# Longer scan chunks, reordered output products and early count loads in a graph kernel

## What was changed

The 25 chunks of 125 columns become 17: one of 100 columns, fifteen of 191, one of 160. The scan's loops on DVE, SP and ACT, which went two chunks at a time, are written out. The scans' buffers are laid out anew in the arena (inputs first), `flag`, `sign` and `limit` go into the arena, and the gathered rows `agg` move from the arena's start to behind the first layer's node values, so that the count slots at the start are free earlier. In the first node stage PE does a step's output products before the next step's transposes; the output products then wait for DVE's first read of the step before instead of its end. SP issues the count loads of the first two blocks before the layer: for the first layer after the last features of the first node stage, for the second after the first layer's last blocks, without waiting for the last node results.

```diff
-SJ = 125
-SCHUNKS = COLS // SJ
+SJ = 191
+SFIRST, SLAST = 100, 160
+SSIZES = [SFIRST] + [SJ] * 15 + [SLAST]
+SSTARTS = [sum(SSIZES[:g]) for g in range(len(SSIZES))]
+SCHUNKS = len(SSIZES)
...
-        scan_out = areas(0, 2, SJ * D, SJ, D)
         INLEN = (SJ + 1) * ROW
-        scan_in = areas(SCAN, 2, INLEN, INLEN)
-        agg = area(0, W, D)
+        scan_in = areas(0, 2, INLEN, INLEN)
+        scan_out = areas(2 * INLEN, 2, SJ * D, SJ, D)
+        flag, sign, limit = areas(2 * INLEN + 2 * SJ * D, 3, SJ, SJ)
         half = [areas(HZ * P // 2 * 2 * h, 2, HZ * P // 2, HZ, P, dt=BF16) for h in range(2)]
         ys = [area(12544 + 9408 * k, W, YW, dt=BF16) for k in range(2)]
+        agg = area(12544 + 9408, W, D)
...
-            def scan_load(g, h, i):
-                if not at_start(g):
+            def scan_load(g, h):
+                at, n = SSTARTS[g], SSIZES[g]
+                if g >= 2:
                     sp.wait_ge(c_scan, g - 1)
...
+                sp.dma_start(scan_in[h][:, ROW:(n + 1) * ROW],
+                             edge_view(by_src, 1)[:, at * ROW:(at + n) * ROW]).then_inc(c_in[h], 16)
-            paired(sp, SCHUNKS, scan_load)
+            for g in range(SCHUNKS):
+                scan_load(g, g % 2)
...
             def counts_in(q, b, h):
-                if not at_start(b):
-                    sp.wait_ge(r_built, b + (q * BLOCKS - 1))
+                early = 2 * (b == 0) if at_start(b) else 0
+                if q or not at_start(b):
+                    sp.wait_ge(r_built, b + (q * BLOCKS - 1 + early // 2))
                 sp.dma_start(dst_row[h], dst_rows[bass.ds(b, 1), :].to_broadcast([P, P])).then_inc(r_row[h], 16)
                 for z in range(2):
-                    if not at_start(b):
-                        sp.wait_ge(r_half, b * 2 + (2 * q * BLOCKS - 3 + z))
+                    if q or not at_start(b):
+                        sp.wait_ge(r_half, b * 2 + (2 * q * BLOCKS - 3 + early + z))
                     sp.dma_start(half[h][z].rearrange("p k i -> p (k i)"),
                                  counts[z][bass.ds(b * P, P), :]).then_inc(r_in[h][z], 16)
...
-                blocks_with_nodes(sp, lambda b, h: counts_in(q, b, h), nodes_in)
+                blocks_with_nodes(sp, lambda b, h: None if at_start(b) else counts_in(q, b, h), nodes_in)
+                if not q:
+                    for b in range(2):
+                        counts_in(1, b, b)
                 for h in range(2):
                     sp.wait_ge(r_put[h], 16 * (q + 1) * B_HALF[h])
                 load(LATE, 1, LATE // 2)
...
             sp.wait_ge(m_cat, STEPS)
             sp.wait_ge(p_row, 16)
+            for b in range(2):
+                counts_in(0, b, b)
             for q in range(2):
-                sp.wait_ge(m_done, (q + 1) * STEPS)
                 layer(q)
...
-            nc.tensor.transpose(ps_turn[0:D, P:2 * P], scan_out[0][:, SJ - 1, :], ident[:, :]).then_inc(k_turned, 1)
+            nc.tensor.transpose(ps_turn[0:D, P:2 * P], scan_out[0][:, SLAST - 1, :], ident[:, :]).then_inc(k_turned, 1)
...
                     elif not (isinstance(g, int) and g == 0):
-                        pe.wait_ge(m_done, g)
+                        pe.wait_ge(m_chain, g * 13 - 12)
...
                 def body(g, h, i):
+                    outputs(g)
                     turn_features(g + 1, 1 - h)
-                    outputs(g)
                     hidden(g + 1)
...
-                        before_it = none if isinstance(g, int) and g == 0 else scan_out[1 - h][:, SJ - 1, at:at + 1]
-                        op = V.tensor_tensor_scan(scan_out[h][:, :, at], ctl[:, :], e[:, 1:SJ + 1, f],
+                        before_it = scan_out[1 - h][:, SSIZES[g - 1] - 1, at:at + 1] if g else none
+                        op = V.tensor_tensor_scan(scan_out[h][:, 0:n, at], ctl[:, 0:n], e[:, 1:n + 1, f],
                                                   before_it, op0, op1)
                 op.then_inc(c_scan, 1)
-            paired(dve, SCHUNKS, scan)
+            for g in range(SCHUNKS):
+                scan(g, g % 2)
```

More of the change, by code:

```diff
@@ L68 @@
 EPS = 1e-5
+assert sum(SSIZES) == COLS
 assert E % P == 0 and SUPER % 2 and SCHUNKS % 2 and STEPS * SW == W and RT % 2 == 0
@@ L184, in areas @@
             return [area(at + k * step, *shape, dt=dt) for k in range(n)]
-        SCAN = 2 * SJ * D
         col_i = area(35300, P * 2, dt=I32)
@@ L228, in build @@
         assert at <= BIGW
-        scan_out = areas(0, 2, SJ * D, SJ, D)
         INLEN = (SJ + 1) * ROW
-        scan_in = areas(SCAN, 2, INLEN, INLEN)
-        agg = area(0, W, D)
+        scan_in = areas(0, 2, INLEN, INLEN)
+        scan_out = areas(2 * INLEN, 2, SJ * D, SJ, D)
+        flag, sign, limit = areas(2 * INLEN + 2 * SJ * D, 3, SJ, SJ)
+        assert 2 * INLEN + 2 * SJ * D + 3 * SJ <= BIGW - W * D
         half = [areas(HZ * P // 2 * 2 * h, 2, HZ * P // 2, HZ, P, dt=BF16) for h in range(2)]
         ys = [area(12544 + 9408 * k, W, YW, dt=BF16) for k in range(2)]
+        agg = area(12544 + 9408, W, D)
         at = 12544 + 2 * 9408
@@ L263, in build @@
         high = pair("high", [P, W], F16)
-        flag = sb("flag", [P, SJ])
-        sign = sb("sign", [P, SJ])
-        limit = sb("limit", [P, SJ])
         whole_c = sb("whole_c", [P, SCHUNKS])
@@ L462, in _ @@
                 :, COLS - 1, A:A + 1]).then_inc(c_next, 16)
-            def scan_load(g, h, i):
-                if not at_start(g):
+            def scan_load(g, h):
+                at, n = SSTARTS[g], SSIZES[g]
+                if g >= 2:
                     sp.wait_ge(c_scan, g - 1)
                 sp.dma_start(scan_in[h][:, 0:ROW],
-                             edge_view(by_src)[:, bass.ds(g * (SJ * ROW), ROW)]).then_inc(c_in[h], 16)
-                sp.dma_start(scan_in[h][:, ROW:INLEN],
-                             edge_view(by_src, 1)[:, bass.ds(g * (SJ * ROW), SJ * ROW)]).then_inc(c_in[h], 16)
-            paired(sp, SCHUNKS, scan_load)
+                             edge_view(by_src)[:, at * ROW:(at + 1) * ROW]).then_inc(c_in[h], 16)
+                sp.dma_start(scan_in[h][:, ROW:(n + 1) * ROW],
+                             edge_view(by_src, 1)[:, at * ROW:(at + n) * ROW]).then_inc(c_in[h], 16)
+            for g in range(SCHUNKS):
+                scan_load(g, g % 2)
             def node_load(mode):
@@ L700, in _, with scan_store @@
             nc.scalar.activation(root[:, :], last[:, :], ACT.Sqrt).then_inc(n_root, 1)
-            def scan_store(g, h, i):
+            def scan_store(g, h):
+                at, n = SSTARTS[g], SSIZES[g]
                 act.wait_ge(c_scan, g + 1)
-                act.dma_start(edge_view(running)[:, bass.ds(g * (SJ * D), SJ * D)],
-                              scan_out[h].rearrange("p j f -> p (j f)")).then_inc(c_out[h], 16)
-            paired(act, SCHUNKS, scan_store)
+                act.dma_start(edge_view(running)[:, at * D:(at + n) * D],
+                              scan_out[h][:, 0:n, :].rearrange("p j f -> p (j f)")).then_inc(c_out[h], 16)
+            for g in range(SCHUNKS):
+                scan_store(g, g % 2)
             def node_step(mode):
@@ L1250, in _, with scan @@
                                         ALU.mult, ALU.add))
-            def scan(g, h, i):
-                dve.wait_ge(c_in[h], i * 32 + 32)
-                if not (isinstance(g, int) and g == 0):
+            def scan(g, h):
+                n = SSIZES[g]
+                dve.wait_ge(c_in[h], g // 2 * 32 + 32)
+                if g:
                     dve.wait_ge(c_scan, g)
                 e = scan_in[h].rearrange("p (j f) -> p j f", f=ROW)
-                V.tensor_tensor(flag[:, :], e[:, 1:SJ + 1, A], e[:, 0:SJ, A], ALU.is_equal).then_inc(c_flag, 1)
+                V.tensor_tensor(flag[:, 0:n], e[:, 1:n + 1, A], e[:, 0:n, A], ALU.is_equal).then_inc(c_flag, 1)
                 dve.wait_ge(c_flag, g * 3 + 1)
-                V.tensor_reduce(whole_c[:, bass.ds(g, 1)], flag[:, :], AX, ALU.min)
-                V.tensor_scalar(sign[:, :], flag[:, :], 2.0, -1.0, ALU.mult, ALU.add).then_inc(c_flag, 1)
-                if isinstance(g, int) and g == 0:
+                V.tensor_reduce(whole_c[:, g:g + 1], flag[:, 0:n], AX, ALU.min)
+                V.tensor_scalar(sign[:, 0:n], flag[:, 0:n], 2.0, -1.0, ALU.mult, ALU.add).then_inc(c_flag, 1)
+                if g == 0:
                     V.tensor_copy(first_cont[:, :], flag[:, 0:1])
                     V.tensor_copy(edge_key[:, 0:1], e[:, 1, A:A + 1])
-                if at_end(g, SCHUNKS):
-                    V.tensor_copy(edge_key[:, 1:2], e[:, SJ, A:A + 1])
+                if g == SCHUNKS - 1:
+                    V.tensor_copy(edge_key[:, 1:2], e[:, n, A:A + 1])
                 dve.wait_ge(c_flag, g * 3 + 2)
-                V.tensor_scalar(limit[:, :], sign[:, :], BIG, None, ALU.mult).then_inc(c_flag, 1)
+                V.tensor_scalar(limit[:, 0:n], sign[:, 0:n], BIG, None, ALU.mult).then_inc(c_flag, 1)
```

(4 more changed lines are left out.)

## What the kernel has to compute

```python
# L0: edge_attr (400000, 32), row = src
seg_sum  = segment_sum(edge_attr, row, N)
seg_max  = segment_max(edge_attr, row, N)
cnt      = segment_sum(ones, row, N)
h = concatenate([seg_sum, where(cnt > 0, seg_max, 0), seg_sum / maximum(cnt, 1), u[batch]])
x = layernorm(x + (relu(h @ W1 + b1) @ W2 + b2))

# L1: two layers, edges plus one self loop for each node
def layer(x, W, b):
    dis = rsqrt(degree of each node, by dst)
    h = x @ W
    return segment_sum(h[s] * (dis[s] * dis[d])[:, None], d, N) + b
x = layernorm(x + layer(relu(layer(x, V1, c1)), V2, c2))
```

## Where the time went without the edit

| | us |
|---|---|
| median of 3 runs | 7812.98 (7812.78 to 7829.29) |
| profiled execution, time | 7803.09 |
| profiled execution, span | 7801.3 |
| scan stage (4585 to 5222): length, DVE busy | 637, 622.2 |
| first node stage (5222 to 5452): length, PE busy, DVE busy | 230, 108.4, 128.1 |
| first layer and start of the second (5452 to 6512): length, PE busy | 1060, 1013.0 |
| rest (6512 to 7800): length, PE busy | 1288, 1186.6 |

### Its profile

How to read it: one execution, slowest core, us unless ns; L and a number is a source line. 1 busy time by engine, 2 the same in 40 slices (tenths; PEclk the granted TensorE clock), 3 DMA queues, 4 the chain that set the end, 5 groups by cost and what they waited for, 6 DMA issues and landing times.

```text
span 7801.3 us, 192071 instructions
## 1 busy us (share of the span) xinstructions
PE 5285.4 (68%) x61441; PEld 4560.1 (58%) x61825; DVE 4988.7 (64%) x9111; ACT 2861.9 (37%) x9653; POOL 3571.4 (46%) x3602
## 2 busy tenths in 40 slices
PE   4666666666666666666666510014999999899998
PEld 4655555555555554554555300003999999899988
DVE  7998888888888888888888379985111111112222
ACT  0127777777777776777777400001000000000000
POOL 2447777777777777777777720013111101011101
PEclk9998888888888887888888555555999999999999
DMA  2115555555555555555555246641998988899998
GB/s 80 38 46 154 168 154 157 163 154 164 158 153 167 154 153 167 153 153 167 154 162 159 70 142 255 245 192 35 391 370 338 341 336 316 347 375 367 357 357 322
DMA packets 1173243, 1625.32 MB, mean 208 GB/s; under 512 B 967948, under 2 KB 1066067, under 8 KB 1071638
## 3 DMA queue, kind: packets, MB, share of 16 engines
q1 hardware_dynamic: 1016534, 1039.00, 39.3%
q10 hardware_dynamic: 39024, 497.40, 16.2%
q0 software_dynamic: 116944, 78.84, 4.0%
HBM read 1048.50 MB, written 567.95 MB: 207 GB/s over the span
## 4 chain that ended last, share of the span: by engine, by line
PE 31%; DMA 20%; issue 16%; DVE 16%; ACT 8%; POOL 5%; ACTq 2%; SPq 1%; DVEq 1%; POOLq 0%
PE ps L963 19%; DVE arena L1276 7%; DMA arena<-in_edge_attr 6%; DMA arena<-counts 5%; POOL by_src L568 5%; DVE arena L1086 4%; ACT arena L652 3%; DMA arena<-comb 3%; PE ps L850 3%; DMA by_src<-arena,rank 3%; ACT arena L631 3%; PE ps L820 2%; PE ps L839 2%; DMA summed<-arena,dst_to 2%; PE ps L873 1%
## 5 line engine op out<-in xcount | busy, mean ns | idle before, releaser
L568 POOL DMA_INDIRECT by_src<-arena,rank x3125 | 3002.8, 961 | 1029.5 <-issue 847.1
L1086 DVE TENSOR_TENSOR arena<-ps,arena 128x1568 bf16<-128x1568 bf16 (+3 forms) x2490 | 2466.7, 1040 | 228.4 <-PE ps L850 227.3
L963 PE MATMUL ps<-arena 128*128 128x192 bf16 x24108 | 2063.4, 248 | 124.0 <-DMA arena<-counts 82.8
L963 PEld LDWEIGHTS ps<-arena 128*128 128x128 bf16 x24108 | 2020.0, 99 | 147.1 <-issue 101.4
L652 ACT CAST arena<-ps 128x392 bf16<-128x392 f32 x3936 | 1843.9, 498 | 9.7 <-PE ps L850 1.0
L850 PE MATMUL ps<-arena 128*128 128x98 bf16 x15744 | 1477.6, 231 | 88.7 <-ACT arena L652 47.7
L839 PE MATMUL ps<-arena 128*128 128x98 bf16 x3125 | 737.1, 236 | 1068.9 <-ACT arena L631 1034.8
L599 POOL DMA_INDIRECT summed<-arena,dst_to x246 | 242.6, 986 | 2196.3 <-DVE arena L1441 2164.6
L1434 DVE TENSOR_REDUCE arena<-ps 128x64 f32<-128x192 f32 x246 | 88.0, 358 | 1812.9 <-PE ps L963 1812.9
L850 PEld LDWEIGHTS ps<-arena 128*128 128x128 bf16 x15744 | 1043.5, 111 | 206.1 <-ACT arena L652 143.2
L839 PEld LDWEIGHTS ps<-arena 128*128 128x128 bf16 x3125 | 321.9, 103 | 1427.1 <-ACT arena L631 1376.8
(11 more groups left out here) (221 smaller groups left out, 6202.5 us busy)
## 6 DMA issues: line engine op xcount, KB each, us to landing
arena<-counts SPq DMA_DIRECT2D x492, 1568.0 KB, 10.8
counts<-arena ACTq DMA_DIRECT2D x246, 1568.0 KB
running<-arena ACTq DMA_DIRECT2D x25, 4000.0 KB, 14.5
arena<-comb SPq DMA_DIRECT2D x781, 128.0 KB
arena<-by_src SPq DMA_DIRECT2D x25, 2062.5 KB, 16.5
by_src<-arena,rank POOLq DMA_INDIRECT x3125
arena<-in_edge_attr SPq DMA_DIRECT2D x781, 64.0 KB
arena<-dst_rows SPq DMA_DIRECT2D x246, 64.0 KB, 9.7
```

The lines of the kernel that those rows point to most:

```text
L568: nc.gpsimd.indirect_dma_start(out=by_src, out_offset=bass.IndirectOffsetOnAxis(ap=rank[r][:, k:k + 1], axis=0), in_=rows[r][:, k, :], in_ ...
L963: mm = nc.tensor.matmul(ps_out[h], half[h][z][:, k, :], ys[q][:, z * HZ + k, :], start=(z == 0 and k == 0), stop=(z == 1 and k == HZ - 1))
L1086: op = V.tensor_tensor(o[:, z * size:(z + 1) * size], columns[:, :, :].unsqueeze(1).to_broadcast([P, size, m, 2]), key(k).rearrange("p (k ...
```

## Forecast, written ahead of the run

Three stages in a row were taken to set the time, each with one engine or chain ending last. 57 + 56 + 19 = 132 us off takes 7813 to 7681 us; predicted 7685 us, range 7655 to 7720.

## On the chip

Run time went down by 1.7%.

| | before | changed |
|---|---|---|
| median, us | 7821.14 (4 runs, 7812.78 to 7829.41) | 7696.1 (4 runs, 7667.82 to 7700.35) |
| profiled execution, time, us | 7803.09 | 7700.35 |
| profiled execution, span, us | 7801.3 | 7698.6 |

The ratio changed / before is 0.9832, 95% interval [0.9805, 0.986]: about 125 us faster by the medians, and 110 to 153 us by the interval. The forecast was 7685 us, 7655 to 7720.

What follows compares the result with a forecast made beforehand.

Steps and rivals of the forecast that it cites:

- the scan stage 57 us net: Scan stage: 25 chunks become 17, saving 55 us fixed parts and perhaps 5 us openings, less 3 us larger last store.
- The slope read from two single scans: Scan stage: 415 ns for 123 columns against 362 ns for 98 gives about 2.1 ns a column.
- strongest way to a slower kernel: Scan stage: chunk load and store serialise, 47 us a chunk against 34 us of scans, ending near 7915 us; slower 0.02.
- the first node stage 56 us: First node stage: output products ahead overlap the 4.8 us wait, steps fall from 15.4 to about 11 us, 56 us off.
- 9 and some 10 us, nearly all on the chain: Layer starts: counts loaded ahead remove the waits and their issue in first and second layer, 19 us together.

Runs made afterwards that it cites:

- the scans alone: Kernel before with only the 17 written-out chunks and new buffer layout, node stage order and count loads as before: 7749.48 us against 7811.72.
- the order alone: Kernel before with output products ahead of the next transposes and waiting for VectorE's first read instead of the result's end: 7754.31 us against 7811.72.
- the early counts alone: Kernel before with both layers' count loads issued early and the gathered rows moved, scans and order as before: 7810.5 us against 7811.72.

## Review

### Why the prediction was right, and where one term failed

The main cause of the measured 125 us is two gains of nearly the same size, each on the chain that sets the end: fewer and longer scans, and output products that no longer stand between two pieces of VectorE's work. Each was measured by itself: the scans alone took 7749.48 us and the order alone 7754.31 us, where the kernel before, timed beside them, took 7811.72 us. These are 62 and 57 us; the early counts alone took 7810.5 us, a gain of 1 us that is not clear of noise. The three add up to 121 us.

The forecast gave the scan stage 57 us net: a fixed part of 107 ns in each of 8 x 64 scans that go, 5 us for fewer chunk openings, less 3 us for the larger last store. This held. Three lengths of scan give 372, 445 and 509 ns for 125, 160 and 191 columns, so 111 ns are fixed. The scans proper fell from 591 to 534 us and the openings from 31.2 to 23.7 us, together 64.6 us, and the last store grew by 1.9 us. The slope read from two single scans of the kernel before, 2.12 ns a column, was within 2% of the 2.08 to 2.09 measured. The Trainium skill, in "DVE: opcode table, instruction layouts, handler registers and perf-mode slots", section 6 on datapath and trigger behaviour, says that the built-in scan runs at half throughput; the trace agrees. Other operations of VectorE with two inputs took 625 ns for 448 elements and 389 to 397 ns for 224, which is 1.0 ns for each further element, half of the scan's 2.08 to 2.09 ns a column.

The forecast's strongest way to a slower kernel was that load and store of a long chunk would follow each other and take 47 us. They run side by side: a load of 3151.5 KB landed in 24.7 us and a store of 6112 KB in 23.5 us (medians), 48 us together, inside chunks of 34 us, and VectorE waited for none of them after the first chunk.

The forecast gave the first node stage 56 us: steps of 15.4 us would become steps of 11, because two paths, VectorE's own 10.6 us and the 10.7 us from transposes to output products, would be left side by side. This held: steps took 10.5 to 11.1 us, and with the order alone the stage, counted from the last scan, fell from 241.8 to 182.0 us. What the forecast did not say is that the order and the relaxed wait share the gain: with the order but the old wait, which holds the products until the result of the step before is complete, it was 208.0 us.

The step that failed is the forecast's "9 and some 10 us, nearly all on the chain" for counts loaded ahead of both layers. In the traces the first layer gained: its count products start straight behind the last node result instead of 8.5 us later, and from that result to the layer's last product it took 1158 to 1164 us in three kernels with early counts against 1170 to 1177 us in four without. In the total of the kernel with the early counts alone this gain could not be seen. The second layer gained nothing: from the first layer's last product to the end of the second layer's second block it was 53.9 us before and 54.1 us after. The reason is shown. While the early counts, 6.3 MB, are on their way, the first layer's last scatter takes 7.72 us in place of 2.15 and the last node load 5.24 in place of 2.67, and both are on the chain: 8.1 us lost ahead of the start that was to be gained. With those counts issued behind the last node load, and nothing else altered, scatter and load took 2.14 and 2.75 us and the stretch 44.7 us. The forecast looked at what the counts wait for and not at what their bytes delay. The Trainium skill, in "DMA: Bandwidth & Descriptors", section "Issuing engines are not separate DMA queues", says that transfers of all issuing engines run on the same 16 DMA engines and interleave; the trace agrees. The scatter comes from GpSimd and the counts from SyncE, and in the stretch of scatter and load the DMA engines were 0.78 busy, where they were 0.18 busy before.

The total came near the forecast because the failed term was small and the scans gave some 6 us more than was put down for them. These two misses have opposite signs and nothing to do with each other, so that the total came this close is partly luck; that each of the two large terms came out is not. After the first scan the traces differ by 127.4 us; the sum forecast was 132.

### What to carry to other kernels

Where one engine runs many short instructions back to back, two lengths of the same instruction already in the profile give the fixed part, and the gain of longer pieces follows (here 55 us were forecast for the scans proper and 57 measured). Where a step's period is longer than the busiest engine's work in it, look for an in-order engine that holds ready work behind work that must wait, and for a semaphore wait on the end of a chain where the first read of the buffer would do. A transfer moved earlier is not free: ask which small transfers on the chain run in the new slot, and issue the large one behind them.

### What was not expected of the hardware

In both kernels the first chunk's scans are faster than the columns account for. In the kernel before, the chain has the first chunk's 64 scans of 125 columns at

```profile
4588.07 19.91 DVE arena L1276 x64
```

which is 311 ns each, where later chunks take 372 ns for the same length; in the changed kernel the first chunk's scans of 100 columns take

```profile
4612.81 16.60 DVE arena L1288 x64
```

259 ns, where 111 ns and 2.09 ns a column would make 320. The instruction differs in one operand: the first chunk starts from a constant, the later ones from a column in memory that the chunk before left. About 61 of the 111 ns that each later scan costs beside its columns thus seem to go with that operand. The transfers beside the later chunks are not the reason: in the last 10 us of the last chunk before, when no transfer ran, the scans still came every 370 ns. The operand was not tested by itself.

The first chunk's flags, a comparison that takes 380 ns in every other chunk of the kernel before, took 8 us there, and ended with a GpSimd addition that had begun earlier:

```profile
4573.71 13.38 POOL L578 TENSOR_TENSOR arena<-arena,b_s 128x6272 f32<-128x6272 f32 x1 [34.70 <-DMA arena<-in_x]
...
4579.36 7.97 DVE L1258 TENSOR_TENSOR flag<-arena 128x125 f32<-128x125 f32 x1 [23.49 <-DMA arena<-by_src]
```

The addition ends at 4587.09 us and the comparison at 4587.33, and in all seven traces the comparison ends 0.19 to 0.24 us behind the addition. So the shorter first chunk, whose data can land earlier, starts its scans no earlier: in the changed kernel too the first comparison takes 8.8 us and ends with the addition. No run left the addition out. The Trainium skill, in "SBUF — State Buffer", section "SBUF: two separate sides", says that VectorE and GpSimd share a pair of ports as an exclusive lock held for the whole instruction, and that a VectorE operation with two inputs in SBUF needs it when GpSimd's operation reads SBUF; the trace agrees, since the comparison has two such inputs.
